# Message tiles and searches on 128 partitions, x for layer 2 loaded ahead of its rows, and one-hots made while a root is awaited

**Profiler page.** How to read it: one execution, slowest core, us unless ns; L and a number is a source line. 1 busy time by engine, 2 the same in 40 slices (tenths; PEclk the granted TensorE clock), 3 DMA queues, 4 the chain that set the end, 5 groups by cost and what they waited for, 6 DMA issues and landing times.

```text
span 660.0 us, 9540 instructions
## 1 busy us (share of the span) xinstructions
PE 596.6 (90%) x3305; PEld 366.0 (55%) x3305; DVE 418.7 (63%) x1050; ACT 224.0 (34%) x582; POOL 363.2 (55%) x351
## 2 busy tenths in 40 slices
PE   5999999999999999499889999999588989899981
PEld 4766667666666676244445554685244545455540
DVE  3789987786767567548764655651436657566673
ACT  2546665665654332122213201142023223231110
POOL 5476778777676200477877775100675767564200
PEclk9999999999999999889989999999689999899995
DMA  5641233333232113233233332023343345342310
GB/s 155 165 144 52 80 93 104 89 89 96 80 97 83 39 57 133 86 96 88 82 97 96 102 101 76 26 97 113 109 123 118 114 118 149 105 133 83 92 32 20
DMA packets 28981, 62.89 MB, mean 95 GB/s; under 512 B 7166, under 2 KB 16395, under 8 KB 28928
## 3 DMA queue, kind: packets, MB, share of 16 engines
q0 software_dynamic: 16336, 40.77, 21.8%
q1 hardware_dynamic: 12318, 21.20, 9.9%
q10 hardware_dynamic: 274, 0.25, 0.2%
HBM read 49.38 MB, written 12.80 MB: 94 GB/s over the span
## 4 chain that ended last, share of the span: by engine, by line
PE 70%; issue 9%; DMA 8%; POOL 5%; DVE 5%; ACT 2%; POOLq 0%; ACTq 0%
PE agg L678 38%; PE own L644 8%; POOL ring L498 5%; PE agg L563 5%; DMA rows<-messages 4%; PE own L563 4%; PE turn L596 4%; PE agg L660 3%; PE mix L596 3%; PE turn L609 2%; DMA ring<-rows,rows_of 2%; PE turn L617 1%; PE mix L617 1%; DMA wn<-w_neigh 1%; ACT range_junk L866 1%
## 5 line engine op out<-in xcount | busy, mean ns | idle before, releaser
L498 POOL DMA_INDIRECT ring<-rows,rows_of x300 | 319.2, 1064 | 224.4 <-DMA rows<-messages 98.2
L678 PE MATMUL agg<-messages,counts 125*128 125x512 f16 x1500 | 410.0, 387 | 1.0 <-DVE messages L998 0.9
L678 PEld LDWEIGHTS agg<-messages,counts 125*128 125x128 f16 x1500 | 142.9, 99 | 143.1 <-issue 17.7
L854 ACT ACTIVATE features<-turn,bias_t 128x125 f32<-128x125 f32 x100 | 31.1, 363 | 147.6 <-PE turn L609 147.6
L644 PE MATMUL own<-ws,features 128*125 128x256 f32 x300 | 79.8, 388 | 0.0
L1133 DVE TENSOR_REDUCE h<-agg 125x256 f32<-125x512 f32 x50 | 34.6, 691 | 61.6 <-PE agg L678 56.2
L1099 DVE TENSOR_TENSOR hot<-early 128x896 f16<-128x896 f16 (+1 forms) x80 | 53.6, 670 | 31.1 <-PE mix L596 30.4
L596 PE MATMUL turn<-hot 128*128 128x125 f16 x260 | 65.3, 259 | 3.8 <-DVE hot L1104 2.6
L644 PEld LDWEIGHTS own<-ws,features 128*125 128x125 f32 x300 | 55.9, 190 | 15.2 <-issue 4.2
L1104 DVE TENSOR_TENSOR hot<-early 128x375 f16<-128x375 f16 (+1 forms) x160 | 61.5, 427 | 0.0
L925 ACT ACTIVATE small<-small 125x1 f32<-125x1 f32 x50 | 14.7, 294 | 131.3 <-DVE small L1288 131.0
(11 more groups left out here) (155 smaller groups left out, 561.7 us busy)
## 6 DMA issues: line engine op xcount, KB each, us to landing
ring<-rows,rows_of POOLq DMA_INDIRECT x300
rows<-messages SPq DMA_DIRECT2D x6, 750.0 KB
out<-hot SPq DMA_DIRECT2D x25, 125.0 KB
hot<-x SPq DMA_DIRECT2D x16, 125.0 KB
features<-xt SPq DMA_DIRECT2D x5, 375.0 KB, 3.5
rows<-messages SPq DMA_DIRECT2D x3, 625.0 KB
rows<-messages SPq DMA_DIRECT2D x3, 500.0 KB
rows<-messages SPq DMA_DIRECT2D x3, 375.0 KB
```

The lines of the kernel that those rows point to most:

```text
L498: nc.gpsimd.indirect_dma_start(out=ring[:, n % RING, :], out_offset=None, in_=rows, in_offset=bass.IndirectOffsetOnAxis(ap=rows_of[:, ROUN ...
L678: ins = nc.tensor.matmul(agg_of(layer, pos)[:, :], counts[:, d, NP * of:NP * of + 128], messages[:, of, :], start=(q == 0), stop=(q == NT ...
```

**Old kernel.**

| stretch of the trace | what runs | PE busy | granted PE clock | DMA share | GB/s |
|---|---|---|---|---|---|
| whole span, 660.0 us | | 596.6 us (90%) | 0.965 | | 95 |
| 0 to 35 | messages of layer 0, loads of x^T | 26.71 of 35 | 1.00 | 0.57 | 158 |
| 258 to 271 | tail of the stores of layer 1 | 12.05 of 13 | 1.00 | 0.35 | 116 |
| 271 to 300 | gathers of layer 1 begin | 20.37 of 29 | 0.82 | 0.30 | 88 |
| 450 to 464 | tail of the stores of layer 2 | 10.98 of 14 | 0.97 | 0.32 | 107 |
| 464 to 479 | gathers of layer 2 begin | 10.22 of 15 | 0.68 | 0.36 | 107 |
| 484 to 632 | layer 2, most of it | 139.18 of 148 | 0.98 | 0.38 | 112 |

**Computes.**

```python
inv_deg = where(deg > 0, 1 / maximum(deg, 1), 0)[:, None]
h = x
for l in range(3):
    agg = segment_sum(h[src], dst, num_segments=n) * inv_deg
    h = h @ W_self[l] + agg @ W_neigh[l] + bias[l]
    if l < 2:
        h = relu(h)
x = layernorm(x + h)
W = zeros((256, 256)).at[src, dst].set(edge_weight)   # entries inside 256 x 256
out = layernorm(x + x @ W)
```

**Patch.** It has three parts. First, `messages` and `rows` take 128 partitions in place of 125, so the stores move 128 partitions each, and so do the loads of the search for edges (`heads`, found rows, windows, weights); `features` is padded to 128 columns in each half, on the host too. The list `edges` moves into memory that is used later for counts. Second, in layer 2 the first three x tiles are issued ahead of the six stores. Third, in layer 2 the one-hots for the next gathered tile are made between the variance and the wait for its root, not behind the residual's bias, and one transpose stands at column 9 in place of 16.

```diff
-        messages = sb("messages", [NP, NT, 2 * D], F16)
-        features = sb("features", [128, NT, KT * NP], F32)
+        messages_all = sb("messages", [128, NT, 2 * D], F16)
+        messages = messages_all[0:NP, :, :]
+        features = sb("features", [128, NT, KT * 128], F32)
...
-        heads_i, junk = tmp_i[:, B0:B0 + HEADS], tmp[:, B0 + 240:B0 + 240 + ROWS]
+        heads_i, junk = wide_tmp_i[:, B0:B0 + HEADS], wide_tmp[:, B0 + 240:B0 + 240 + ROWS]
...
-        found_i = area(B1, 5, HEAD, tmp_i)
+        found_i = area(B1, 5, HEAD, wide_tmp_i)
...
-        win_flat = area(B2, 5, 2 * WIN, tmp_i)
-        win = win_flat.rearrange("p k (n two) -> p k n two", two=2)
+        win_flat = area(B2, 5, 2 * WIN, wide_tmp_i)
+        win = win_flat[0:NP, :, :].rearrange("p k (n two) -> p k n two", two=2)
...
-            return [own[s % 2], agg[0], agg[2], own[(s + 1) % 2], agg[1]][pos % 5][0:NP, 0:D]
+            return [own[s % 2], agg[0], agg[2], own[(s + 1) % 2], agg[1]][pos % 5][:, 0:D]
...
-                    sp.dma_start(rows.rearrange("(p t) f -> p t f", t=NT)[:, first:last, :], messages[:, first:last, :]
+                    sp.dma_start(rows.rearrange("(p t) f -> p t f", t=NT)[:, first:last, :], messages_all[:, first:last, :]
                                  ).then_inc(rows_stored, 16)
...
-            store_rows(2)
             sp.wait_ge(w1_ok, 4)
             for pos in range(SLOTS):
                 load_x(pos)
+            store_rows(2)
...
-                        if q == 16:
+                        if q == 9:
                             turn_h(2, pos - 2)
...
-            act.dma_start(heads_i, heads.rearrange("(a r) -> a r", a=1).broadcast_to([NP, HEADS])
+            act.dma_start(heads_i, heads.rearrange("(a r) -> a r", a=1).broadcast_to([128, HEADS])
...
-            def norm(value, at, pos, var, root):
+            def norm(value, at, pos, var, root, made=0):
                 step(v.bn_stats(small[:, at:at + 6], value))
                 v.memset(small[:, 60:61], 0.0)
                 v.bn_aggr(small[:, at + 6:at + 8], small[:, at:at + 6]).then_inc(var, 1)
+                if made:
+                    make_hot_g(made)
                 dve.wait_ge(root, pos + 1)
...
-                norm(z, 0, pos, var_ok, root_ok)
+                following = ORDERS[2][pos] + 1
+                norm(z, 0, pos, var_ok, root_ok, 2 * NGATHER + following if following < NGATHER else 0)
                 v.tensor_scalar(z, z, small[:, 6:7], small[:, 9:10], ALU.subtract, ALU.mult).then_inc(h_ok, 1)
                 if pos + 1 < NT:
                     add_bias(pos + 1)
-                if gathers(2, pos) and ORDERS[2][pos] + 1 < NGATHER:
-                    make_hot_g(2 * NGATHER + ORDERS[2][pos] + 1)
...
-    rows = nc.dram_tensor("rows", (N, 2 * D), F16, kind="Internal").ap()
+    rows = nc.dram_tensor("rows", (128 * NT, 2 * D), F16, kind="Internal").ap()
```

More of the change, by code:

```diff
@@ L183, in build @@
         ring = sb("ring", [128, RING, 2 * D], F16)
-        edges = sb("edges", [128, NS, 2 * ROUNDS], I32)
         rows_of = sb("rows_of", [128, NS * ROUNDS], I32)
@@ L191, in build @@
         bias_t = sb("bias_t", [128, LAYERS, KT], F32)
-        win_all = sb("win", [NP, 3 * WIN], F32)
-        win_w, win_s, win_j = (win_all[:, WIN * q:WIN * q + WIN] for q in range(3))
+        win_all = sb("win", [128, 3 * WIN], F32)
+        win_w, win_s, win_j = (win_all[0:NP, WIN * q:WIN * q + WIN] for q in range(3))
         h_mem = sb("h", [128, 2 * D], F32)
@@ L227, in five @@
             return view[:, B0 + 910 + 6 * k:B0 + 915 + 6 * k]
-        thr_i, thr, cnt, fine, row_i, start_i = (five(k, v) for k, v in enumerate((tmp_i, tmp, tmp, tmp, tmp_i, tmp_i)))
+        thr_i, thr, cnt, fine, row_i, start_i = (five(k, v) for k, v in enumerate((wide_tmp_i, wide_tmp, wide_tmp, wide_tmp, wide_tmp_i, wide_tmp_i)))
         def strip(k, n, view=wide_tmp):
@@ L236, in build @@
         junk_g = wide_16[:, 2 * (B0 + 1190):2 * (B0 + 1190) + NS * ROUNDS].rearrange("p (j n) -> p j n", j=NGATHER)
+        edges = wide_tmp_i[:, B3 + 1340:B3 + 1340 + NS * 2 * ROUNDS].rearrange("p (g k) -> p g k", k=2 * ROUNDS)
         tile_g = wide_tmp[:, B3 + 1230:B3 + 1230 + NS * ROUNDS].rearrange("p (g k) -> p g k", k=ROUNDS)
         y, source_tile = (tmp[:, B0 + 1250 + WIN * q:B0 + 1250 + WIN * q + WIN] for q in range(2))
-        found_i = area(B1, 5, HEAD, tmp_i)
+        found_i = area(B1, 5, HEAD, wide_tmp_i)
         rows_b = tmp_i[:, B1:B1 + ROWS]
@@ L290, in halves @@
         def halves(slot):
-            return slot[:, 0:KT * NP].rearrange("p (k n) -> p k n", k=KT)
+            return slot.rearrange("p (k n) -> p k n", k=KT)
         def features_of(tile):
@@ L298, in h_of @@
                 return h_mem[0:NP, D * (pos % 2):D * (pos % 2) + D]
-            return (h_mem[0:NP, 0:D], h_mem[0:NP, D:2 * D], win_all[:, 0:D])[pos % 3]
+            return (h_mem[0:NP, 0:D], h_mem[0:NP, D:2 * D], win_all[0:NP, 0:D])[pos % 3]
         def x_slot(pos):
@@ L377, in _ @@
                 sp.dma_start(features[:, poses[0]:poses[-1] + 1, :],
-                             xt[:, KT * NP * poses[0]:KT * NP * (poses[-1] + 1)].rearrange(
-                                 "p (t n) -> p t n", n=KT * NP)).then_inc(xt_in[group], 16)
+                             xt[:, KT * 128 * poses[0]:KT * 128 * (poses[-1] + 1)].rearrange(
+                                 "p (t n) -> p t n", n=KT * 128)).then_inc(xt_in[group], 16)
             sp.dma_start(ws[:, :, :], self_w[0]).then_inc(ws_in, 16)
@@ L484, in _ @@
             nc.gpsimd.indirect_dma_start(
-                out=win_w, out_offset=None, in_=ew.rearrange("(n a) -> n a", a=1),
+                out=win_all[:, 0:WIN], out_offset=None, in_=ew.rearrange("(n a) -> n a", a=1),
                 in_offset=bass.IndirectOffsetOnAxis(ap=start_i[:, 0:1], axis=0),
@@ L643, in own_product @@
                 for k in range(KT):
-                    ins = nc.tensor.matmul(own_of(layer, pos)[0:NP, 0:D], halves(features_of(tile))[:, k, :],
+                    ins = nc.tensor.matmul(own_of(layer, pos)[0:NP, 0:D], halves(features_of(tile))[:, k, 0:NP],
                                            ws[:, k, :], start=(k == 0), stop=(k == KT - 1))
@@ L818, in hi_of @@
                 act.wait_ge(msg_ok, NT * layer + pos + 1)
-                nc.scalar.activation(messages[:, pos, 0:D], msg_of(layer, pos), ACT.Copy, scale=SCALE
+                nc.scalar.activation(messages_all[:, pos, 0:D], msg_of(layer, pos), ACT.Copy, scale=SCALE
                                      ).then_inc(hi_ok, 1)
@@ L853, in keep_h @@
                 for k in range(KT):
-                    ins = nc.scalar.activation(halves(features_of(ORDERS[layer][pos]))[:, k, :],
+                    ins = nc.scalar.activation(halves(features_of(ORDERS[layer][pos]))[:, k, 0:NP],
                                                turn[0][:, k * NP:(k + 1) * NP], ACT.Relu,
@@ L997, in low @@
                 dve.wait_ge(hi_ok, NT * layer + pos + 1)
-                v.scalar_tensor_tensor(out=messages[:, pos, D:2 * D], in0=msg_of(layer, pos), scalar=SCALE,
-                                       in1=messages[:, pos, 0:D], op0=ALU.mult, op1=ALU.subtract).then_inc(lo_ok, 1)
+                v.scalar_tensor_tensor(out=messages_all[:, pos, D:2 * D], in0=msg_of(layer, pos), scalar=SCALE,
+                                       in1=messages_all[:, pos, 0:D], op0=ALU.mult, op1=ALU.subtract).then_inc(lo_ok, 1)
             def find_row(o):
@@ L1081, in make_keys @@
                 if t == 0:
-                    v.tensor_scalar(place_alone, places, thr[:, t:t + 1], None, ALU.subtract).then_inc(keys_ok, 1)
+                    v.tensor_scalar(place_alone, places, thr[0:NP, t:t + 1], None, ALU.subtract).then_inc(keys_ok, 1)
                     return
-                step.go(v.tensor_scalar(place_alone, places, thr[:, t:t + 1], None, ALU.subtract))
+                step.go(v.tensor_scalar(place_alone, places, thr[0:NP, t:t + 1], None, ALU.subtract))
                 step(v.tensor_scalar(y, sources, 62.0, 1.0 / NP, ALU.subtract, ALU.mult))
@@ L1198, in _ @@
                         dve.wait_ge(rows_in, 32)
-                        step(v.tensor_tensor(junk, rows_a, rows_b, ALU.is_gt))
-                        v.tensor_reduce(small[:, 41:42], junk, AX.X, ALU.max).then_inc(temps_done, 1)
+                        step(v.tensor_tensor(junk[0:NP, :], rows_a, rows_b, ALU.is_gt))
+                        v.tensor_reduce(small[:, 41:42], junk[0:NP, :], AX.X, ALU.max).then_inc(temps_done, 1)
                 if d == 0 or d in PLACES_BY:
@@ L1439 @@
         "x": np.asarray(x),
-        "xt": np.ascontiguousarray(np.asarray(x).reshape(NT, NP, KT, 128).transpose(3, 0, 2, 1).reshape(
-            128, NT * KT * NP)),
+        "xt": np.ascontiguousarray(np.pad(np.asarray(x).reshape(NT, NP, KT, 128).transpose(3, 0, 2, 1),
```

(1 more changed line is left out.)

**Outcome.** The kernel now needs 5.8% less time.

The changed kernel takes 623.82 us (median of four, 623.02 to 624.55) against 661.87 us beside it, a ratio of 0.942 with an interval of 0.9393 to 0.9447: 38 us faster.

A forecast was written before the change was run, and what follows sets the result against it. PE was taken to bound most of the run, held at both layer boundaries by late rows stores and gathers. Gains of 10 + 12 + 6 + 1 = 29, less 1 for collisions, gave 28 us: 634 us, range 627 to 643.

The forecast's parts named there:

- The main cause: At both layer boundaries: 128 partitions let stores use all engines, the last landing in some 2.5 us, so gathers start earlier.
- five engines of 16: Stores of message rows: the DMA share of 0.32 to 0.35 with 125 partitions was set beside 0.31 for five engines.
- Layer 1: Start of layer 1: gathers start about 10 us earlier and the whole shift counts, 10 us; low clock gives nothing more.
- Start of layer 2: Layer 2's start: gathers about 11 us earlier, worth 11 us, plus 1 us of low clock behind it.
- x ahead of the rows: Layer 2: x no longer queues behind the stores, so the 7.7 us wait on DVE goes.
- The one-hots: Layer 2: made in the wait for the root, they are ready in time, saving 6 of PE's 7.7 us wait.
- The transpose at column 9: Layer 2's dense products: the earlier transpose costs nothing because its input is ready; no gain was counted.
- The opening: Start of the kernel: the wider searches for edges may save 1 us.
- The allowance for collisions: Whole kernel: 1 us taken off the summed gain of 29 us for new collisions.
- The way to the other side: Layer boundaries: stores on every engine delay loads and gathers, POOL stays the bound, about 668 us; chance of slower 0.02.

**Why the prediction was right in its main cause and too small in its sizes.**

**The main cause.** The stores of the message rows. With 125 partitions a store moved at a DMA share of 0.29 to 0.35, and the last one of a layer landed 12.8 to 13.4 us after its issue; with 128 partitions the share was 0.46 at 185 GB/s and the last one landed after 1.73 us. The gathers of layers 1 and 2 therefore began 11 to 12 us earlier in their layers. With stores of 125 partitions put back alone the kernel took 650.3 us against 623.8: 26.4 of the 38 us. Nearly all the rest, 12.0 us (the two make 38.4), is the new place of the one-hots together with the new column of one transpose: with both put back it took 635.8 us, and its trace shows 11.2 us of that in layer 2, where they act. The forecast had both causes, but its largest miss is here: it gave 6 us to the one-hots and nothing to the column.

**Why 125 is slow.** The forecast read five engines of 16 from a share near 0.31. Stores cut into 120 and 5 partitions, with the same bytes, took 627.1 us, and the last one landed 2.0 to 2.1 us after its issue, so neither the bytes nor being short of 128 makes 125 slow. The Trainium skill says so outright (DMA: Bandwidth & Descriptors, "Why a DMA increments its semaphore by 16 and not by 1"): a DMA runs on the largest number of engines up to 16 that divides the slowest dimension of both sides. By that rule 125 gives 5, 120 gives 15 and 128 gives 16, and the three times agree. The traces also hold every update of the semaphore on which the stores land, and these can be counted. The 18 stores of a run made 108 updates with 125 partitions (before, and with those stores put back), six each: one within 1 us of the issue and five later. With 128 partitions they made 288, 16 each, close together when the store landed (within 0.2 us for the last one). The 18 pairs of 120 and 5 partitions made 393, where 16 and 6 a pair would be 396. Taken as one update for each engine, and one of SP where fewer than 16 take part, this is 5, 16, and 15 with 5.

The 13 us are mostly a queue and not the length of one small store. Before, after the last store of layer 2 was issued at 450.48 us, 20 more updates came with data until 463.86, which is four stores at five each: three larger ones were still under way.

**Layer 1, forecast 10 us, measured 11.6.** The forecast said that POOL's gathers set the pace until 329 us, so that the whole shift of the gathers counts. That held: they began 11.1 us earlier in the layer. The low clock in that stretch (0.53 from 275 to 286 us) gave at most 0.5 us beyond the shift, as forecast. The 1.6 us that the term is short come mainly from the shift itself, taken as 10.

**Start of layer 2, forecast 12 us, measured 14.5.** The forecast was 11 us of shift and 1 us of low clock. The shift of the gathers was 11.6 us, about as forecast. Mis-sized was what lay behind it: the second stretch of low clock (0.66 from 483 to 488 us), which alone is worth 1.6 us between the fourth and fifth dense tiles, and the waits for the ring, which went altogether. The forecast allowed 1 us of low clock for both.

**x ahead of the rows.** The forecast took PE's wait of 7.7 us as removed by the new order. The wait did go, but because of the stores: with x behind the fast stores again the kernel took 623.4 us, no loss. With slow stores and x ahead PE waited 8.9 us for the gathers instead, and the first four dense tiles of layer 2 took 33.3 us against 34.5 before. The new order is worth nothing beside fast stores, and little beside slow ones.

**The one-hots, forecast 6 us, measured 9.3 in the trace.** This step failed, and it is the largest single miss. The forecast counted 6 of the 7.7 us that PE waited for the one-hots, because POOL's pace of gathers would take back the rest; it took nothing, since PE's waits for gathers after are 1.3 us in that stretch, as they were 1.2 us before. And the forecast put at nothing the low clock that can follow such a wait: 0.57 between 569 and 573 us, worth 1.7 us. The sum 7.7 + 1.7 is 9.4.

**The transpose at column 9, seven products earlier than at 16, forecast to be worth nothing.** It costs nothing, as argued, but it is worth 8.3 us when the one-hots stand behind the bias, and 0.7 us when they stand in their new place. ACT had the copy and the range checks in its program ahead of the root. The late transpose released them just before the root was wanted, with 1.6 us of range checks; the root came 1.3 us late, and all that stood behind it on DVE moved, the one-hots too. Either repair does most of the work: with the column alone put back 624.5 us, with the one-hots alone 627.5, with both 635.8. I read the 1.66 us that DVE waited for the root as a price of the root and did not ask what ACT had been doing.

**The opening, forecast 1 us, measured 1.3.** It is read from the start of layer 1, at 256.34 us before and 255.06 after. Runs whose code is the same up to there differ in it by up to 1.0 us (254.09 to 255.06 us), so the opening gave between 1.3 and 2.3 us; with one trace of before this says little, and no run had the searches alone put back.

**The allowance for collisions, 1 us,** was spent on nothing. The way to the other side, that stores on every engine would hold up loads and gathers (668 us, a figure that no sum supports), did not come about: the gathers of both layers began earlier. The stretches sum to 37.3 us (1.3 + 11.6 + 14.5 + 9.3 + 0.6). All terms of the forecast were short, so their errors added up; this put the time below the range.

**What to carry to other kernels.**

Give a large DMA a number of partitions that 16 divides, or cut it so that the large part has a divisor near 16, as 120 has 15: here 128 gave 623.8 us, 120 with 5 gave 627.1 and 125 gave 650.3. A DMA share that stays near 0.31 while such a DMA runs hints at five engines of 16. The share does not count the engines, though: storing the same messages it was 0.66 at 178 GB/s with 120 and 5 partitions, and 0.46 at 185 GB/s with 128. When a wait of PE is removed, look for low clock that stood behind it and add it, read from the granted clock and not only from the waits. When an operation on one engine waits for a short one on another (here a root of 0.29 us), look at what the other engine had queued ahead of it and what released that.

**What the runs showed of the hardware.**

A single wait of PE of 2.2 us between full streams of products was followed by a stretch at the lower clock in some places and not in others: of the three such places before, behind one (569 to 573 us, clock 0.57), of the three with the one-hots and the column put back, behind two (484 to 490 us at 0.72, 515 to 520 at 0.66), and with the one-hots alone put back, where the waits were at most 1.1 us, behind none. The same waits, 7.7 and 7.6 us in sum, thus cost 9.3 us in one trace and 10.9 in the other. The last store of 125 partitions landed 12.8 us after its issue in layer 1 and 13.3 to 13.4 us after it in layer 2, in both kernels that have it, whether x was queued behind it or ahead of it. A store of 125 partitions updated its semaphore 6 times, one of 128 partitions 16 times, and the first of the six came within 1 us of the issue, with the data still to land.
